# Routing's distances in three parts inside the first step, their exponential beside the attention's, the weights inside the second step

## What was changed

The eleven VectorE operations of `pair_distances` are cut in three: four stand ahead of step 0's first gate, three behind it, four ahead of its fourth gate. Their exponential goes from behind step 0 on ScalarE to just ahead of the attention's exponential in step 0. `pair_weights` goes from behind step 1 to ahead of its fourth gate. A `next_silu` is added on ScalarE ahead of the first `take_xsT`. Nothing else is computed, and nothing is left out.

```diff
+        def is_first(k):
+            return isinstance(k, int) and k == 0
@@ VectorE
-            def pair_distances():
-                link(nc.vector.scalar_tensor_tensor(tmp[:, 0], sc, -1.0, sc, ALU.mult, ALU.max))
-                for c in range(2):
-                    link(nc.vector.tensor_tensor(dist[:, c], per_tok(top[:, c, :]), sc, ALU.subtract))
-                    link(nc.vector.tensor_tensor(tmp[:, 1], tmp[:, 0], per_tok(top[:, c, :]), ALU.max))
-                    link(nc.vector.scalar_tensor_tensor(keep[:, c], tmp[:, 1], JITTER2, dist[:, c], ALU.mult, ALU.is_ge))
-
+            def distances_of(c):
+                if c == 0:
+                    link(nc.vector.scalar_tensor_tensor(tmp[:, 0], sc, -1.0, sc, ALU.mult, ALU.max))
+                link(nc.vector.tensor_tensor(dist[:, c], per_tok(top[:, c, :]), sc, ALU.subtract))
+                link(nc.vector.tensor_tensor(tmp[:, 1], tmp[:, 0], per_tok(top[:, c, :]), ALU.max))
+                link(nc.vector.scalar_tensor_tensor(keep[:, c], tmp[:, 1], JITTER2, dist[:, c], ALU.mult, ALU.is_ge))
+
+            def scale_distances():
                 link(nc.vector.tensor_tensor(tmp[:, 0], keep[:, 1], oh[:, 0], ALU.mult))
                 link(nc.vector.tensor_tensor(keep[:, 1], keep[:, 1], tmp[:, 0], ALU.subtract))
                 link(nc.vector.tensor_scalar(dist, dist, 0.0, None, ALU.max))
@@ step on VectorE
             def step(k, p, bf2_of=None, resid_of=None, bo_of=()):
+                if is_first(k):
+                    distances_of(0)
                 gate(k, 0)
+                if is_first(k):
+                    distances_of(1)
@@
                 values_T(k + 1)
+                if is_first(k):
+                    scale_distances()
+                if isinstance(k, int) and k == 1:
+                    pair_weights()
                 gate(k, 3)
@@
             step(0, 0)
-            pair_distances()
             step(1, 1, bo_of=(0, 1, 2, 3))
-            pair_weights()
@@ step on ScalarE
                 gates(k, 5)
+                if is_first(k):
+                    exp_of_distances()
                 exps(k)
@@
+            next_silu()
             take_xsT(0, 0, 0)
@@
             step(0, 0)
-            exp_of_distances()
             step(1, 1)
```

## The computation

```python
def _route(scores):
    vals, idx = jax.lax.top_k(scores, 2)
    t1 = vals[:, 0:1]
    mask1 = (t1 - scores) / jnp.maximum(jnp.abs(scores), t1) > 2 * JITTER_EPS
    p1 = jax.nn.softmax(jnp.where(mask1, neg_inf, scores), axis=-1)
    mult1 = jnp.take_along_axis(p1, idx[:, 0:1], axis=-1)
    t2 = vals[:, 1:2]
    mask2 = (t2 - scores) / jnp.maximum(jnp.abs(scores), t2) > 2 * JITTER_EPS
    scores2 = jnp.where(onehot0, neg_inf, scores)
    p2 = jax.nn.softmax(jnp.where(mask2, neg_inf, scores2), axis=-1)
    mult2 = jnp.take_along_axis(p2, idx[:, 1:2], axis=-1)
    return jnp.concatenate([mult1, mult2], axis=-1), idx

inter = silu(h1) * h3 * g[:, :, None]     # experts, g from mult
out = x + attention_layer(xn) + experts(xn)
```

## Where the time went without the edit

| | |
|---|---|
| median (lowest to highest) | 411.98 us (411.38 to 412.0) |
| profiled execution, its own time / span | 412.28 / 410.4 us |
| busy share PE / DVE / ACT / POOL | 92% / 87% / 72% / 47% |
| chain that ended last, by engine | PE 73%, DVE 13%, ACT 5%, issue 4%, DMA 3% |
| mean granted TensorE clock, share of full speed | 0.974 |
| step 0, first product of an expert tile | 54.21 us; step 0's last tile starts at 71.78 |
| ScalarE from 73.95 us (end of step 0) | load of Exp's table 1.28, attention's exponential 1.06, copy of ysb 0.26, load of Silu's table 1.28 and its spare operation 0.20, then Exp's table again from 77.99, 1.28 |
| ScalarE at 57.19 us, before step 0's first Silu | table load 1.28 |
| VectorE, `pair_weights` | 106.13 to 108.30 us: 0.68, 0.87 for two, 0.55 |

### Profiler output for the unedited kernel

One profiled execution on the slowest core, in us unless ns is written; L12 is line 12 of the kernel. 1 busy time (PEld: TensorE's weight loads), 2 busy tenths in 40 slices (PEclk: granted clock), 3 DMA queues, 4 the chain that ended last, 5 costly groups with the idle time before them and its releaser, 6 DMA issues.

```text
span 410.4 us, 11826 instructions
## 1 busy us (share of the span) xinstructions
PE 379.5 (92%) x3655; PEld 343.3 (84%) x3656; DVE 355.1 (87%) x922; ACT 294.1 (72%) x745; POOL 194.2 (47%) x222
## 2 busy tenths in 40 slices
PE   4989489679999999999999999999999998998896
PEld 4989479679899999999999999989997676685675
DVE  2688947878999999999999999998999999997975
ACT  2599067767667777777778687776868689985873
POOL 3559424546466566676667666666563000000020
PEclk9999669969999999999999999999999999999999
DMA  8992255626565656565656565656550353123132
GB/s 249 261 310 78 77 161 183 224 64 178 177 183 155 183 175 188 183 183 181 181 180 185 171 186 169 177 157 191 170 147 9 90 157 91 26 79 104 29 100 77
DMA packets 59459, 62.25 MB, mean 152 GB/s; under 512 B 23199, under 2 KB 46627, under 8 KB 59297
## 3 DMA queue, kind: packets, MB, share of 16 engines
q1 hardware_dynamic: 53728, 52.69, 44.0%
q0 software_dynamic: 4544, 8.86, 7.1%
q10 hardware_dynamic: 1152, 0.27, 0.3%
HBM read 51.44 MB, written 10.81 MB: 152 GB/s over the span
## 4 chain that ended last, share of the span: by engine, by line
PE 73%; DVE 13%; ACT 5%; issue 4%; DMA 3%; POOL 1%; SPq 0%; POOLq 0%; ACTq 0%; DVEq 0%
PE bank L1392 16%; PE bank L1409 14%; PE bank L1399 11%; PE bank L1322 7%; PE bank L1358 5%; PE bank L1435 4%; PE bank L1423 4%; PE bank L1383 2%; PE bank L1245 2%; PE bank L1373 2%; PE bank L1253 1%; DVE rsum L796 1%; PE bank L1267 1%; DMA xsb<-scratch_xn,token 1%; DMA wg_sb<-in_gate 1%
## 5 line engine op out<-in xcount | busy, mean ns | idle before, releaser
L492 POOL DMA_INDIRECT scratch_ys<-ysb,pair x71 | 74.8, 1054 | 83.0 <-ACT ysb L1126 67.6
L485 POOL DMA_INDIRECT xsb<-scratch_xn,token x71 | 76.6, 1079 | 29.4 <-issue 17.7
L1392 PE MATMUL bank<-xsT,w_sb 128*128 128x128 f32 x568 | 80.2, 285 | 5.8 <-ACT xsT L1120 5.8
L1392 PEld LDWEIGHTS bank<-xsT,w_sb 128*128 128x128 f32 x568 | 70.6, 195 | 9.8 <-ACT xsT L1120 6.4
L1409 PE MATMUL bank<-w_sb,inter 128*128 x568 | 76.5, 278 | 1.7 <-issue 0.6
L1409 PEld LDWEIGHTS bank<-w_sb,inter 128*128 128x128 f32 x568 | 69.7, 193 | 3.1 <-issue 2.8
L1399 PE MATMUL bank<-xsT,w_sb 128*128 128x128 f32 x426 | 60.7, 280 | 0.9 <-ACT act L1113 0.9
L1399 PEld LDWEIGHTS bank<-xsT,w_sb 128*128 128x128 f32 x426 | 54.6, 196 | 1.3 <-ACT act L1113 1.1
L1112 ACT ACTIVATE act<-bank 64x128 f32<-64x128 f32 x71 | 19.1, 269 | 39.7 <-PE bank L1392 37.6
L837 DVE TENSOR_TENSOR inter<-bank,act 128x384 f32<-128x384 f32 x71 | 39.6, 558 | 2.4 <-ACT xsT L1120 0.2
L1322 PEld LDWEIGHTS bank<-kT,qbd 64*128 64x128 f32 x512 | 31.2, 188 | 9.8 <-issue 4.1
(11 more groups left out here) (185 smaller groups left out, 797.0 us busy)
## 6 DMA issues: line engine op xcount, KB each, us to landing
w_sb<-in_w SPq DMA_DIRECT2D x71, 448.0 KB
w_sb<-scratch_ys SPq DMA_DIRECT2D x16, 256.0 KB, 3.3
xT<-in_xt SPq DMA_DIRECT2D x8, 256.0 KB, 6.1
x_sb<-in_x SPq DMA_DIRECT2D x8, 256.0 KB, 6.8
w_sb<-in_w SPq DMA_DIRECT2D x1, 2048.0 KB, 9.0
scratch_xn<-xn_sb SPq DMA_DIRECT2D x8, 256.0 KB, 5.5
scratch_turned<-on SPq DMA_DIRECT2D x15, 128.0 KB
outT<-scratch_turned SPq DMA_DIRECT2D x60, 32.0 KB
```

The source lines that it names most:

```text
L485: nc.gpsimd.indirect_dma_start(xsb[:, j % 3, :], None, xn, bass.IndirectOffsetOnAxis(ap=token[:, j:j + 1], axis=0)).then_inc(slots_in[j % ...
L492: nc.gpsimd.indirect_dma_start(ys, bass.IndirectOffsetOnAxis(ap=pair[:, j:j + 1], axis=0), ysb[:, j % 3, :], None, bounds_check=2 * NTOK - ...
L1392: last = nc.tensor.matmul(h1_bank[i % 3][:, c * P:(c + 1) * P], w13_sb[:, i % 3, c * P:(c + 1) * P], xsT[:, p, :], start=True, stop=True)
```

## Timing with the edit

Change in run time: -1.4%.

| | median (lowest to highest) | ratio to the kernel before, 95% interval |
|---|---|---|
| before | 411.71 us (411.38 to 412.0) | |
| changed | 405.83 us (405.04 to 407.72) | 0.9858 [0.9833, 0.9884] |

The kernel became 1.4% faster, 5.9 us by the medians. One further execution of the changed kernel ran at a mean granted clock of 0.665 throughout and took 540.01 us; it is left out of the medians, the range and the ratio.

What follows compares the result with a forecast made beforehand. The prediction took TensorE's products to bound the kernel, except one pause at the end of step 0. Gains of 4.4, 2.2, 0.3 and 0.3 us less 0.8 made 6.4, giving 405.6 us, between 403.9 and 407.6.

Steps and rivals of the forecast that it cites:

- the granted clock of 0.50 behind the pause: Work from 84.18 to 89.04 us, after TensorE's idle 5.06 us: clock should hold, work take about 2.6 us, 2.2 gained.
- The first: End of step 0: ScalarE's work takes 5.7 us from 73.95, so TensorE goes on at about 79.8, not 84.18; 4.4 gained.
- The early load of Silu's table: Added table load on ScalarE: saves perhaps 0.3 us.
- The slip of VectorE in step 0: Last four distance operations overfill an idle 1.29 us; later gates slip by some 0.8 us, TensorE by about 0.5.
- The weights: 2.2 us of work moved from a packed VectorE to a place with an idle 1.3 us: perhaps 0.3 gained.
- the rest of the chain is TensorE's products: Behind the changed places, the chain of waits is TensorE's products, so the 6.4 us gain should reach the end.
- the sum of 6.4 us: Whole kernel: total gain forecast, 4.4, 2.2, 0.3 and 0.3 us less 0.8, expected to reach the end.
- the 0.8 us taken off for delays of VectorE: Deduction from the total gain: delays of VectorE may take back 0.8 us.

## Review

### Why the prediction was right

Forecast were 405.6 us, between 403.9 and 407.6. The measured 405.83 us, and 405.85 us when the changed kernel was timed again, lie close to it.

**The main cause.** Before, ScalarE did a separate job between step 0 and step 1 (load Exp's table, wait 1.97 us for VectorE's distances, exponential, load Silu's table), and TensorE idled 5.06 us for the turned rows that ScalarE makes behind it. The change takes the whole job off that path. The products of step 1's second tile start at 79.20 us instead of 84.18, 4.98 us earlier. With the exponential on ScalarE put back alone the kernel took 3.0 us more (408.81 against 405.85 us), and those products came 2.86 us later. Two loads and the exponential's 0.63 us, less the 0.53 us that it had added to ScalarE's list inside step 0, make 2.7 of this; the other 0.16 us stood before it. The rest of the old pause, the wait for VectorE, went with the distances: with only the exponential left there, TensorE paused 2.29 us, not 5.06.

**The clock.** It was forecast that the granted clock of 0.50 behind the pause, with a price of 2.2 us, would go. From those products to the first transpose of the next queries took 84.18 to 89.04 us before, 4.86, and takes 79.20 to 81.87 after, 2.67: 2.19 us. With the exponential put back it was 82.06 to 84.73, also 2.67, in the one execution traced, behind a pause of 2.29 us. Spare products that kept TensorE busy through the pause gave the same eight products 1.06 us instead of 2.07, which shows that the idle TensorE lay behind it, and of 5.55 us by which they had delayed it 2.3 were won back by step 2. The Trainium skill, page "TensorE: Matmul & The Clock Gate", Part 1, says that a hardware block gates TensorE's clock by how busy it has been and that the moment differs between runs of the same kernel. The traces here agree on both: in two traces of the changed kernel the first tile of step 0 starts at 53.88 and 53.87 us, and its second group of products takes 1.49 us in one and 0.83 in the other.

**The terms.** Together these are 4.98 + 2.19 = 7.17 us. The first was forecast as 4.4. Of the 4.98 us, 0.33 stood already at step 0's first expert products (53.88 against 54.21 us), and about as much of it at ScalarE's first copy, 6 us into the kernel and ahead of everything that was changed (5.80 against 6.11): by that the two traces differ and not the kernels. ScalarE's work from the end of step 0 to the turned rows took 5.5 us and not 5.7. The last 0.1 us is the forecast's own: 73.95 + 5.7 is 79.65, where it wrote 79.8.

**The early load and VectorE's slip.** The early load of Silu's table was put at 0.3 us and measures 0.64 where it was taken out. The slip of VectorE in step 0 was put at 0.5 us for TensorE, without a term of its own in the sum. It shows as a stop of 0.38 us and costs more than the stop: TensorE's lead over the kernel before is 0.95 us at step 0's second tile (58.53 against 59.48) and only 0.38 and then 0.21 behind that stop (72.30 against 72.68, 74.23 against 74.44). ScalarE reaches its table load 0.31 us earlier (73.64 against 73.95), which is what it had at the start. So the two cancel.

**The weights.** It was forecast that they gain 0.3 us by moving into a place where VectorE idled 1.3 us. They gain nothing that shows. That idle time was a wait for TensorE, and it goes with the rest of the change: VectorE is busy without a gap from 79.07 to 132.08 us, and with the weights put back alone it shows no idle time in that place either. TensorE stops for 1.15 and 0.53 us in step 1, and the lead of 7.17 us shrinks to 4.8 at the start of step 2 (97.99 against 102.78 us); in step 2 the stop of 0.94 us is gone, and the lead is back at 7.2 us at the last Exp load (371.72 against 378.94). With the weights put back alone VectorE's list was longer by 0.15 us over both places together, from 79.14 to 101.67 us. By time this stays open within about 1.4 us, since that kernel's median was 407.21 us with an interval overlapping the changed kernel's.

**What was right for a partly wrong reason.** The forecast let the gain reach the end because "the rest of the chain is TensorE's products". In step 1 and behind it, it is VectorE that carries the gain. Its gate behind the pause comes 4.98 us earlier (79.07 against 84.05), and the 1.94 us that it idled in step 1 before are gone: 6.9 us, which is its lead where both kernels have done the weights (101.45 against 108.34). So the clock's 2.2 us reach the end as waits that VectorE no longer has. This is read from the traces and not tested by itself. The changed kernel timed again bears this out: there TensorE was 0.35 us later at the eight products and VectorE 0.38 us earlier at its gate than in the first trace, and the kernel was 0.23 us ahead at the last exponential.

In the sum of 6.4 us, 4.4 was too low by 0.3, the early load too low by 0.3, the weights too high by 0.3, and the 0.8 us taken off for delays of VectorE stands against about 0.7 us that its slip took from TensorE's lead in step 0. Put right, the sum is 6.8 us, and the traces differ by 6.9 without the 0.3 at the start. That the forecast of 6.4 lies nearer to the medians, 5.9 us apart and 6.3 when timed again, is luck. The two traces are 7.4 us of span apart. That is in part the choice of executions: the traced one of the kernel before took 412.28 us, 0.57 above its median, and that of the changed kernel 405.04 us, 0.79 below. Four of the changed kernel's nine executions took 404.8 to 405.4 us at a mean clock of 0.983, the others up to 408.0 at 0.975 to 0.979. One place where a clock is lost was seen in two other kernels' traces, in the drain: the same four wide products took 3.66 us with the weights put back and 3.35 us with 40 spare products, instead of 1.96. That the slower executions of the changed kernel lose their time there was not traced, nor why the kernel before has no execution at 0.983.

### What to carry to other kernels

Look for an operation of another function's table standing alone between two stages: here it cost two table loads beside itself, and moved next to an operation of the same function it cost only itself. Its input must then be made early, in places where its engine's timeline shows idle time. A pause of TensorE is to be priced with the products behind it, at their duration and at that of the same products elsewhere; here that added 2.2 us to 5.0. To see whether a gain at one engine reaches the end, follow the engine that shows no idle time behind it, here VectorE. And moving work from one packed stretch of an engine into another moves the stop and not the end.

### What was not expected of the hardware

- A pause does not decide by its length alone whether the clock falls. With the exponential put back TensorE idled 0.47, 0.53 and 2.29 us between 76 and 82 us at a clock of 1.00 throughout; in the kernel with 20 spare products idle times of 1.37 and 0.51 us were followed by windows at 0.89 and 0.69, although TensorE was busy for all of the second. In the kernel with 40 spare products, the same up to there, idle times of 1.58 and 0.51 us left the clock at 1.00.
- A table load costs 1.28 us and nothing more that shows: the exponential put back ended at 79.76 us, the load began at 79.77 and the Silu behind it at 81.07. The Trainium skill, page "ScalarE: Activation LUTs", "What ACT_TABLE_LOAD costs", adds a drain of about 1.38 us to each switch. By that page's figure, as an estimate, the two loads would have cost 2.8 us more than the 2.86 us by which the products came later; the measurement decides against it here.
- One float32 product of 128x128 is two instructions in the trace and takes 0.225 us at full clock (80 in 9.0 us for 40 products).
- The gathered rows of step 1's second tile came late, with TensorE waiting 0.47 to 1.58 us for them, in five of the eight traces (0.95 us in the changed kernel's second trace and not at all in its first).
